# A fused decoder layer on one core: the selective scan with its features on the partitions, and its first stages laid out anew

**Profiler page.** One profiled execution on the slowest core, in us unless ns is written; L12 is line 12 of the kernel. 1 busy time (PEld: TensorE's weight loads), 2 busy tenths in 40 slices (PEclk: granted clock), 3 DMA queues, 4 the chain that ended last, 5 costly groups with the idle time before them and its releaser, 6 DMA issues.

```text
span 721.1 us, 13615 instructions
## 1 busy us (share of the span) xinstructions
PE 641.5 (89%) x4764; PEld 498.0 (69%) x4765; DVE 410.7 (57%) x953; ACT 279.1 (39%) x567; POOL 217.7 (30%) x218
## 2 busy tenths in 40 slices
PE   0999996999999977999878999999828999999995
PEld 0954444567777655656556888888627999999995
DVE  4549997666666654935634655555474444444441
ACT  1358884222222225212536566655512232323230
POOL 0910001677777754007300000000101323232311
PEclk9999997999999999999969999999957999999998
DMA  8000001111111107700070000000181111101110
GB/s 263 3 0 0 1 0 45 45 44 45 44 44 44 44 0 247 290 3 1 1 233 2 17 17 17 16 17 16 46 278 31 32 36 36 34 31 36 33 22 0
DMA packets 38570, 38.08 MB, mean 53 GB/s; under 512 B 6838, under 2 KB 34970, under 8 KB 38522
## 3 DMA queue, kind: packets, MB, share of 16 engines
q1 hardware_dynamic: 33178, 32.24, 13.6%
q0 software_dynamic: 2208, 5.14, 2.6%
q10 hardware_dynamic: 3136, 0.07, 0.3%
HBM read 26.92 MB, written 5.13 MB: 44 GB/s over the span
## 4 chain that ended last, share of the span: by engine, by line
PE 56%; DVE 15%; issue 14%; POOL 8%; ACT 3%; DMA 2%; POOLq 0%; SPq 0%; DVEq 0%; ACTq 0%
PE banks L2061 12%; PE banks L2072 11%; DVE arena L1024 5%; PE banks L1919 4%; PE banks L1944 2%; POOL arena L438 2%; PE banks L1949 2%; PE banks L1962 2%; DVE arena L1036 2%; POOL arena L423 2%; PE banks L1895 2%; PE banks L1958 2%; PE banks L1825 2%; PE banks L1548 2%; PE banks L1572 2%
## 5 line engine op out<-in xcount | busy, mean ns | idle before, releaser
L2072 PE MATMUL banks<-arena,prob_b 128*128 x368 | 83.1, 379 | 0.0
L2061 PE MATMUL banks<-ybuf 128*128 128x128 f32 x560 | 80.3, 279 | 0.0
L2061 PEld LDWEIGHTS banks<-ybuf 128*128 128x128 f32 x560 | 73.9, 196 | 1.1
L2072 PEld LDWEIGHTS banks<-arena,prob_b 128*128 128x128 f32 x368 | 68.2, 190 | 8.4
L922 ACT ACTIVATE prob_b<-banks,gate_w 128x128 f32<-128x128 f32 x92 | 26.3, 368 | 118.4 <-PE banks L2061 118.4
L1572 PE MATMUL banks<-featT,ybuf 128*128 128x512 f32 x160 | 71.1, 608 | 0.5 <-DVE dts L1000 0.5
L572 POOL DMA_INDIRECT out<-featT,dts x23 | 23.4, 1018 | 122.2 <-DVE featT L1505 122.2
L1572 PEld LDWEIGHTS banks<-featT,ybuf 128*128 128x128 f32 x160 | 31.2, 195 | 39.7 <-issue 39.5
L1318 DVE TENSOR_REDUCE ybuf<-banks 128x12 f32<-128x1848 f32 (+1 forms) x32 | 46.2, 1442 | 19.9 <-PE banks L1919 19.9
L552 POOL TENSOR_TENSOR xres<-xres,ybuf 128x256 f32 x16 | 11.6, 726 | 144.1 <-DVE ybuf L1338 144.1
L1024 DVE SCALAR_TENSOR_TENSOR arena<-arena,conv_w 128x512 f32<-128x512 f32 x72 | 48.9, 744 | 7.6 <-ACT arena L621 7.6
(11 more groups left out here) (346 smaller groups left out, 1344.3 us busy)
## 6 DMA issues: line engine op xcount, KB each, us to landing
arena<-W1T SPq DMA_DIRECT2D x8, 1024.0 KB, 14.2
arena<-W2T SPq DMA_DIRECT2D x8, 1024.0 KB, 10.6
arena<-arena SPq DMA_DIRECT2D x16, 384.0 KB, 3.1
xres<-x SPq DMA_DIRECT2D x4, 512.0 KB, 5.6
...
ybuf<-attn_in_wT SPq DMA_DIRECT2D x1, 1288.0 KB, 11.5
...
```

The lines of the kernel that those rows point to most:

```text
L2061: m = pe.matmul(bank[2 * p + half][:, f * P:(f + 1) * P], w1_now[k][p][:, (4 * half + f) * P:(4 * half + f + 1) * P], xsT[:, p, k, :], sta ...
L2072: m = pe.matmul(bank[4 + p][:, 0:D], hidT[:, p, f, :], w2_of[:, ds(e * NFF + f, 1), :].rearrange("p a n -> p (a n)"), start=(f == 0), stop ...
```

**Starting point.**

| | us |
|---|---|
| median of three runs | 722.4 (721.6 to 722.51) |
| the profiled execution, its own time | 722.88 |
| its span, first to last instruction | 721.1 |
| PE / DVE / ACT / POOL busy | 641.5 / 410.7 / 279.1 / 217.7 |

**Task.**

```python
x1 = layernorm(x); xn = rmsnorm(x1, norm_w)
zxbcdt = xn @ in_w.T                      # 256 -> 512 (z) + 768 (x, B, C) + 8 (dt)
xBC = silu(causal_conv4(xBC) + conv_b)    # 4 taps along time, per feature
dt = softplus(dt + dt_bias); dA = exp(dt * -exp(A_log))
def step(h, inp):                         # 8 heads of 64, state 128
    h = h * dA_t[..., None, None] + dtx_t[..., None] * B_t[:, None, None, :]
    y = einsum('bhpn,bn->bhp', h, C_t)
    return (h, y)
y = scan(...) + D_param * xs
y = rmsnorm(y * silu(z), gnorm_w) @ out_w.T
x = x + x1 + y + gate * retrieved         # then attention, then the experts
```

**Change tried.** First stage: the first four tiles are normalised by themselves, and the weights come after the first 512 tokens' DMA. `norm_w` is applied by ACT when it copies a turned tile, so nothing multiplies the projection weights. Turns of later tiles stand between projections, in one list that also fixes the PSUM bank of each item (`IN_ORDER`). dt comes from 8 matmuls of 512 tokens with 32 columns, one strip of 32 partitions a block, and is turned afterwards. Silu is one ACT operation, for z and for the convolution; DVE keeps only the taps. The residual's scaling moves from POOL to ACT into the loop; POOL scales `w_out`.

Loop: the cumulative decays are made once, stored in DRAM as rows, and a chunk's row is loaded into all partitions (`load_cum`, 512 KB). POOL subtracts the chunk's own sums (`make_seg`), ACT clamps all eight heads with Relu and takes Exp. PE makes state times C and the in-chunk part with features on the partitions, so `transpose_y` goes. Their scale by position comes from a second loaded table (`load_ecum`, two DMAs), and the skip term D is four operations of 128 columns inside `gate`, which now stands right after the state's update for the same chunk.

```diff
+        def in_block(blk):
+            if blk == NBLK - 1:
+                return [("x", NX * blk + f) for f in range(NX)] + [("z", NZ * blk + f) for f in range(NZ)]
+            return [item for q in range(PAIRS) for item in
+                    [("x", NX * blk + 2 * q), ("x", NX * blk + 2 * q + 1)] + [("z", NZ * blk + f) for f in Z_AT[q]]]
+
+        def turns(*pairs):
+            return [("t", n) for n in pairs]
+        IN_ORDER = (turns(0, 1) + in_block(0)[:8] + turns(2, 3) + in_block(0)[8:]
+                    + in_block(1)[:3] + turns(4, 5) + in_block(1)[3:6] + turns(6, 7) + in_block(1)[6:8] + [("d", 0)] + in_block(1)[8:]
+                    + in_block(2)[:4] + [("e", 0)] + in_block(2)[4:]
+                    + in_block(3)[:4] + [("c", 0)] + in_block(3)[4:])
...
+            def load_ecum(t, p, wait):
+                row, used = (sp.snap(t), sp.snap(t - 1)) if wait else (t, 0)
+                if wait:
+                    sp.wait_ge(S("inter_scaled"), used)
+                for a in range(2):
+                    sp.dma_start(ecum_all[a * HP:(a + 1) * HP, p, :, :],
+                                 ecum_dram[ds(row, 1), :].rearrange("t (k a n) -> t k a n", k=NZ, a=2)[:, :, a, :].broadcast_to([HP, NZ, P])
+                                 ).then_inc(S(f"ecum_loaded{p}"), 16)
...
+                    load_cum(2 * i + p, p, True)
+                    load_ecum(2 * i + p, p, True)
                     load_chunk(2 * i + p, p, True)
...
-            pool.wait_ge(S("res_cols"), 2)
-            for t in range(NT):
-                pool.wait_ge(S("xn_ready"), t + 1)
-                pool.tensor_scalar(xres[:, t, :], xres[:, t, :], nrm[:, 1, t:t + 1], nrm[:, 2, t:t + 1], ALU.mult, ALU.subtract
-                                   ).then_inc(S("res_added"), 1)
...
+            def make_seg(t, p):
+                pool.wait_ge(S(f"cum_loaded{p}"), 8 * (t - p) + 16)
+                pool.tensor_tensor(cum_all[:, p, :, :], cum_all[:, p, :, :], heads(cum[:, ds(t * H, H)], P), ALU.subtract).then_inc(S("seg_ready"), 1)
...
+            def keep_turned(n):
                 act.wait_ge(S("xn_turned"), n + 1)
-                act.activation(featT[:, :, 2 * n * P:(2 * n + 2) * P].rearrange("p k (t n) -> p t k n", t=2),
-                               bank[n % 4][:, :].rearrange("p (t k n) -> p t k n", t=2, k=KD), ACT.Copy).then_inc(S("xnT_ready"), 1)
-
-            act.wait_ge(dve_once, at("dt_abs"))
-            act.activation(dt_exp, dt_neg, ACT.Exp).then_inc(act_once, reached("dt_e"))
-            act.activation(a_log[:, :], a_log[:, :], ACT.Exp).then_inc(act_once, reached("a_exp"))
-            act.wait_ge(act_once, at("dt_e"))
-            act.activation(dt_exp, dt_exp, ACT.Ln, bias=1.0).then_inc(act_once, reached("dt_ln"))
-
-
-            def keep_x(blk, f):
+                for k in range(KD):
+                    i = act.activation(featT[:, k, 2 * n * P:(2 * n + 2) * P], in_bank("t", n)[:, k * D:(k + 1) * D], ACT.Identity,
+                                       scale=norm_w[:, k:k + 1])
+                i.then_inc(S("xnT_ready"), 1)
...
+            def silu_z(n):
+                act.wait_ge(S("proj_mm"), in_count("z", n))
+                act.activation(zsT[:, n % NZ, (n // NZ) * BLK:(n // NZ + 1) * BLK], in_bank("z", n)[:, :], ACT.Silu).then_inc(S("zs_ready"), 1)
...
-                act.wait_ge(S("seg_mm"), t + 1)
+                act.wait_ge(S("seg_ready"), t + 1)
                 if wait:
                     act.wait_ge(S("intra_mm"), t - 1)
-                for q in range(2):
-                    i = act.activation(lmat[:, p, 4 * q:4 * q + 4, :], bank[2 + q][:, :].rearrange("p (h n) -> p h n", h=4), ACT.Exp)
-                i.then_inc(S("decay_mat"), 1)
+                act.activation(lmat[:, p, :, :], cum_all[:, p, :, :], ACT.Relu, scale=-1.0).then_inc(S("clamped"), 1)
+                act.wait_ge(S("clamped"), t + 1)
+                act.activation(lmat[:, p, :, :], lmat[:, p, :, :], ACT.Exp, scale=-1.0).then_inc(S("decay_mat"), 1)
...
+            def scale_rows(t):
+                i = ds(t, 1)
+                act.activation(xres[:, i, :].rearrange("p a d -> p (a d)"), xres[:, i, :].rearrange("p a d -> p (a d)"), ACT.Identity,
+                               bias=nrm[:, 2, i], scale=nrm[:, 1, i]).then_inc(S("res_added"), 1)
...
             def gate(t, p, wait):
-                dve.wait_ge(S("y_transposed"), t + 1)
+                dve.wait_ge(S("intra_added"), t + 1)
+                for k in range(NZ):
+                    i = dve.scalar_tensor_tensor(y_in[:, p, k, :], xbcT[:, k, ds(t * P, P)], d_cols[:, k:k + 1], y_in[:, p, k, :],
+                                                 ALU.mult, ALU.add)
+                i.then_inc(S("y_ready"), 1)
...
+                dve.tensor_tensor(gated[:, p, :, :], y_in[:, p, :, :], zsT[:, :, ds(t * P, P)], ALU.mult).then_inc(S("gated_ready"), 1)
...
+                sum_y(t, p)
+                add_state(t)
+                gate(t, p, wait)
...
+            def project_dt():
+                pe.wait_ge(S("xnT_ready"), NT // 2)
+                for k in range(KD):
+                    for blk in range(NBLK):
+                        m = pe.matmul(in_bank("d", 0)[32 * blk:32 * (blk + 1), :], w_in[:, k, IN_W - 32:], featT[:, k, blk * BLK:(blk + 1) * BLK],
+                                      start=(k == 0), stop=(k == KD - 1))
+                m.then_inc(pe_once, reached("dt_mm"))
...
-                pe.matmul(bank[4][:, :], xbc[:, p, NZ + 1, :], state, start=True, stop=True).then_inc(S("inter_mm"), 1)
+                for k in range(NZ):
+                    m = pe.matmul(INTER_BANK[p][:, k * P:(k + 1) * P], state[:, k * P:(k + 1) * P], xbc[:, p, NZ + 1, :], start=True, stop=True)
+                m.then_inc(S("inter_mm"), 1)
...
-                    m = pe.matmul(bank[5][:, h * HP:(h + 1) * HP], lmat[:, p, h, :], xdt[:, p, h * HP:(h + 1) * HP],
-                                  start=True, stop=True)
+                    m = pe.matmul(INTRA_BANK[p][HP * (h % 2):HP * (h % 2 + 1), (h // 2) * P:(h // 2 + 1) * P], xdt[:, p, h * HP:(h + 1) * HP],
+                                  lmat[:, p, h, :], start=True, stop=True)
```

587 lines of the change are left out of this document (305 added, 282 removed).

**Forecast.** PE was taken to bound the projections, PE and the update-to-update chain together the loop. From 722.9, terms of -24.9 (up to the first update) and +0.8 (loop) gave 698.8, stated as 699; likeliest 692 to 706, most weight 687 to 713.

**After the run.** The edit saved 1.6% of the run time.

The changed kernel takes 709.2 us (median of four runs, 708.5 to 712.1) against 722.0 us for the kernel before (719.2 to 722.5). The ratio is 0.984, with a 95% interval of 0.980 to 0.988: faster by 1.6%, which is clear of the noise. It is 10 us above the predicted 699, outside the 692 to 706 of the likeliest case and inside the 687 to 713 that held most of the weight. All timed executions of the changed kernel, these and six later ones, lie between 703.9 and 712.1; those of the kernel before lie between 717.9 and 728.1, three executions in a slower state of the chip (729.6 to 730.2) left aside.

What follows compares the result with a forecast made beforehand.

Steps and rivals of the forecast that it cites:

- the likeliest case: Whole kernel: the forecast's main sum holds, with 692 to 706 us as its own range; chance 0.64.
- B: Loop: transfers and PE's low clock set the period at 9.8 us, time 712; chance 0.13.
- C: First stage: ACT bounds it, ending at 109 us, 13 us later than PE, time 712; chance 0.08.
- Term 1: First stage: PE ends its projections at 96.1 us against 110.37, 14.3 earlier; bounds 93 to 103.
- Term 2: Projections' end to first state update: 17.6 us against 28.3, first update at 113.7; bounds 15 and 20.
- E: The time at which PE ends its projections, from which the steps before the first state update are counted.
- Then ACT in order: Before the first update: a copy, a table load, three Exp and two copies on ACT, done at E + 5.8.
- Term 3: Loop: period 8.9 us in place of 8.84, so +0.8 us over 14 periods; bounds -6 to +13.
- The ring of the gate: Loop chain update, gate, Relu, Exp, `make_m`, next update: 8.45 us, 8.6 with the sums of squares on POOL.
- With a fixed part I take 0.22, so 0.9 for four: Loop, update to gate: four DVE operations of 128 columns at 0.22 us each; 1.5 in place of 2.80 with the update.
- The ring over the chunk's transfer: Loop: DVE's scale multiply, chunk DMA, turns, `chunk_sides`, multiply: 7.7 to 8.7 us, 0.8 more at low clock; 8.9 taken.
- rival A: Loop: the DVE and POOL port lock puts `make_seg` ahead of the gate's multiply; period 10.9, time 727; chance 0.05.

Runs made afterwards that it cites:

- late_wait: Against the changed kernel, ACT waits for the seven small loads behind its first two square roots instead of ahead of them; 706.1 us, ratio 0.974.
- warm_entry: The changed kernel plus PE products of no use between the projections' end and the loop (20, then 6 behind each of four groups); 710.7 us, ratio 0.984.
- entry: Changed kernel with two memory-weight products behind the first chunk's, `decay_matrix(1)` ahead of two copies, `make_m(1)` and `decay_state(0)` ahead of `make_seg(2)`; 705.2 us, ratio 0.975.
- skip_pe: Changed kernel with the skip term as a diagonal-matrix product on PE in the intra product's bank, replacing DVE's four operations; 703.1 us, ratio 0.972.
- both: `chunk_first` and `skip_pe` together, on the changed kernel; 690.2 us, ratio 0.953.
- warm: The changed kernel plus eight PE products of no use per chunk, where PE waits for the chunk's transfer; 711.5 us, ratio 0.983.
- seg_waits: `chunk_first`, with `make_seg` on POOL also waiting for the gate's multiply of the chunk before; 703.6 us, ratio 0.973.
- chunk_first: Against the changed kernel, SP's loop issues the chunk's transfer ahead of the two of the exponentiated row; 721.2 us, ratio 0.998.
- again: The changed kernel once more, unaltered, for a second profile; 709.3 us, ratio 0.981.

**Why the prediction was right, and what it mis-sized.**

The direction, the places and the kind of the main gains held; about half of the gain came (12.8 us, where 23 to 24 were forecast). That 709 lies in the range is in part luck: 706 to 713 was in it for rivals B and C, and C did not happen and B only in a small part. The forecast's 0.2% for what the runs can tell was too fine as well, by the spread of the changed kernel (703.9 to 712.1). In the terms of its own sum, against the profiled execution (712.1, forecast 698.8):

**Term 1 held.** First turn 15.28 (15.0), first projection 18.15 (17.8), end of the projections 95.45 (96.1). dt in four strips ran side by side: its 16 passes took 1.92 us (2.2 forecast; 7.1 if serial):

```profile
54.45 1.92 PE L1633 MATMUL banks<-featT,ybuf 128*32 128x512 f32 x16
```

ACT did not bound the stage, since PE had no gap in it: rival C had no part. That the small loads hold up the start was shown by `late_wait`.

**Term 2 was 4.0 us too small** (21.6, forecast 17.6, bounds 15 to 20), so the first update came 3.4 late (117.06 instead of 113.7).

```profile
98.29 1.29 ACT L682 ACTIVATE arena<-arena 128x512 f32<-128x512 f32 x2
...
100.90 0.59 ACT L718 ACTIVATE prob_b<-banks 64x512 f32<-64x512 f32 x1 [1.32 <-PE banks L1684]
101.51 1.28 ACT L720 ACT_TABLE_LOAD   x1
...
106.29 3.17 PE L1698 MATMUL banks<-gate_w,w_valT 128*128 128x256 f32 x8
107.08 0.37 SPq L370 DMA_DIRECT2D arena<-cum_rows  x1
...
109.49 0.60 ACT L757 ACTIVATE prob_b<-banks 128x512 f32<-128x512 f32 x1 [1.69 <-PE banks L1698]
...
111.75 1.90 POOL L467 TENSOR_TENSOR arena<-arena,dts 128x1024 f32<-128x1024 f32 x1 [1.96 <-DMA arena<-cum_rows]
...
112.13 1.06 ACT L734 ACTIVATE arena<-arena 128x1024 f32<-128x1024 f32 x1
...
115.92 1.04 POOL L487 TENSOR_TENSOR arena<-arena,dts 128x512 f32<-128x512 f32 x1
```

Last came the row for `make_seg(2)`: put at E + 12.0, it was used at E + 16.3 (111.75). Three of its terms were too small. "The last z and two silus" were to end at E + 2.0 and ended at E + 4.1 (99.58; 4.1 in all 13 profiles), for ACT was further behind PE than that. "Then ACT in order" left out that ACT's first copy waits for PE's turns of the memory weights, 1.3 us. And the transfer of the row took 4.5 us (107.08 to 111.6) where the sum had the 3.1 of a chunk in the kernel before. Against these 4.8 us, the store of the table was 0.8 faster than forecast.

The second decay matrix was nearly as late: its Exp ended at 113.19, `make_seg(2)` at 113.65. Here the same step failed, since ACT's copies wait for PE's products of memory weights, which took 3.17 us cold and 1.89 at full clock (`warm_entry`). `entry` moved these steps and took 3.2 us off the stretch of the profiled execution.

**Term 3 was 6.2 us too small** (+7.0 instead of +0.8), and the ring named as the larger was the wrong one. The ring of the gate is 9.10 where the sum said 8.45 and then 8.6. Its Relu and Exp were right (2.21 from Relu to the handoff, 2.25 forecast) and so was `make_m` to the update (3.45 both). The mis-sized step is "With a fixed part I take 0.22, so 0.9 for four": it is 1.57 from the first skip operation to the multiply. The four last 1.33, so 0.33 each, and the multiply waits 0.24 more for the last of them to drain, which the sum left out. `skip_pe` removed the four and the period fell by 0.6 to 0.7, down to the next ring, and `both` shows the ring without them at 7.53. The ring over the chunk's transfer, which the forecast took as the larger (8.9), is no longer than the 8.49 of `skip_pe` at full clock, and `warm` and `seg_waits` show that it doesn't hold the changed kernel either.

The other transfer, that of the row of decays, had no term of its own. The forecast asked whether the row could land too early (rival A), not whether it could land later than 3.8 behind the update. Where it did, the period grew: 11.1 for the first one, in which SP's order holds the row back (issued at 116.96, and at 112.72 in `chunk_first`, where the first period is 8.8), and 9.65 to 9.68 for three others. In the sum, 14 periods at 9.10 instead of 8.9 are 2.8 us, the first period adds 2.0 and the three together 1.7; the second, of 8.9, gives 0.2 back.

In one reading the forecast erred without harm. It took 0.2 off `make_m` because DVE had "nothing of its kind beside it" in the earlier trace rows. But L1110 was beside it there: it came second and waited (1.70). In the period of the earlier trace rows L1110 came first (205.49, 0.36 us ahead) and `make_m` took 2.55.

**The rest**, 3.9 us, lies behind the loop, inside the spread of single executions there (`again`).

The four parts: 698.8 + 3.4 + 6.2 + 3.9 = 712.3, against 712.1.

**The rivals.** B (712, by transfers and the low clock) came closest in number, with C, and is wrong in cause for the period as a rule: `warm` brought the clock back and gained nothing, `both` moved more bytes per microsecond and was 19 us faster. A late transfer did set the first period and the three of 9.65 to 9.68, some 3.7 us in all. A did not happen in this kernel, but its mechanism and its place were right and its price nearly so (2.1 us a period, measured 1.4 to 1.7). It put the row at about 2.5 us behind the update's start and the multiply at 1.5 to 2; they came at 3.4 and 2.2, a margin of 1.2 us, which one swap of two transfers used up.
